# Row maxima of an attention batch: four transposes and one copy, or one transpose and four masked copies

## The chip, the cores and the metric

The kernel runs on one core of one Trainium2 chip. The core has a matrix engine (TensorE, PE in the profile, its weight loads PEld), a vector engine (VectorE, DVE), a scalar engine (ScalarE, ACT), a general engine (GpSimd, POOL) and a queue that issues transfers (SyncE, SP). Each engine works through its own list of instructions in order, and the engines wait for one another by semaphores. The metric is the time of one execution on the device in microseconds (us).

## The reference, cut to what matters

64 batches of 128 tokens of width 128 go through a cross-attention with 16 heads of depth 8 over 120 keys, and then through a mixture of experts (one shared feed-forward net and the two best of eight).

```python
q = split_heads(layernorm(x) @ Wq + bq); k, v = ...          # from ctx, 120 keys
logits = einsum('bhqd,bhkd->bhqk', q, k) / sqrt(8)
attn = softmax(logits, axis=-1)                              # 16 heads, depth 8
x = x + (attn @ v) @ Wo + bo
h = layernorm(x)
out = swiglu(h, shared) + sum over the top 2 of 8 of weight * swiglu(h, expert)
x = x + out
```

The softmax subtracts a maximum for each batch, head and query. How that maximum gets to where it is subtracted is what the change is about.

## The kernel before, in words

Two stages follow each other. The first goes over 32 pairs of batches, one `body` on each engine for a pair, and does attention, routing and the shared net. The second (from about 690 us on) runs the experts; the change does not touch it.

In the first stage the logits are made twice. `scores_of` puts them with queries on the partitions, VectorE takes the row maxima (`maximum`, L648, 16 heads for each query). Then `scores_transposed` makes them again with keys on the partitions, four banks for the four groups of four heads, and adds in the same banks a product of a constant -1 with `maxT`, which subtracts the maximum; ScalarE takes `exp` of that straight out of PSUM (`exps`, L467), and `pv` multiplies with the values. For this `maxT` must hold, in the 32 partitions of a group, for head j of the group in columns 128j to 128j+127, the maxima of that head for 128 queries. As one rounded number would not do, each maximum is split into a high and a low part (`max_split`, L370 and L372 on POOL), which lie in two of the 32 rows; the other rows are zero.

For a batch b of pair n the way is: DVE `maximum` (two halves), POOL `max_split` into `spread`, PE `max_transposed` (L992), ACT `maxT_out` (L460), PE `scores_transposed`.

The order is written by hand and software-pipelined: the body of pair n does the attention of pair n, the maxima of pair n+1 and the shared net of pair n-1 (eight steps of `gate_up`, `silu_of`, `hidden_of`, `down`). The parts that the prediction walks along are, on PE: `gate_up` 3, `max_transposed(n+1, 0)`, `down` 2, `gate_up` 4, `down` 3, a wait for `maxT_ready` of batch 0 (the bank of that transpose is used again), `x2T`, `gate_up` 5, `down` 4, `gate_up` 6 and 7, `down` 5, `max_transposed(n+1, 1)`, `router`; then, in the next body, `scores_transposed(0)`, `down` 6 and 7, a wait for `maxT_ready` of batch 1, `inputs_keys`, `pv`, a wait for the second `exps` of batch 0, `scores_transposed(1)`. On ACT: `silu` 3, `maxT_out(n+1, 0)`, `silu` 4, `xnT_out`, `silu` 5, `x_high_out`, `silu` 6 and 7, a table load for Exp (L558), `maxT_out(n+1, 1)`, `logits_out`; then `exps(0, 0)`, `router_exp`, `exps(0, 1)`, `xT_out`, `k_out`. The first stage has bodies 0 to 31; bodies 1 to 30 hold both the maxima of a next pair and the shared net of the one before. Ahead of them the first pair's maxima are made alone.

Of the kernel before, what the change touches and what calls it, by code (L numbers as in the profile page):

```python
# [9 lines left out]
ACT = mybir.ActivationFunctionType  # L10
AX = mybir.AxisListType

P = 128
# [3 lines left out]
GROUPS, IN_GROUP = 4, 4  # L17
SLOT = 32
HALF_SLOT = 16
LOW_AT = 16  # L20
BANK = 512
EXPERTS, TOP = 8, 2
INNER = 938
# [20 lines left out]

LATER = TILES_B - EXPERTS
WARM_UP, WARM_BETWEEN = 12, 14
SHAPE_CONSTS = [P, IN_GROUP, P, EXPERTS, EXPERTS, LATER, 2]
SMALL_WEIGHTS = [D, D, D, D, EXPERTS, 1, 1, 1]


def build(nc, t):
# [3 lines left out]
    with ExitStack() as ctx:  # L55
        def sb(name, shape, dt=F32):
            return ctx.enter_context(nc.sbuf_tensor(name, shape, dt))
# [4 lines left out]
        def wait_apart(eng, semaphore, value):  # L62

            eng.wait_ge(semaphore, value)
            eng.nop(nofuse=True)

        def columns(packed, widths):

            ends = [sum(widths[:n + 1]) for n in range(len(widths))]
            return [packed[:, end - width:end] for end, width in zip(ends, widths)]  # L70
# [2 lines left out]
        out = t["out"]  # L73

        shape_consts = sb("shape_consts", [P, sum(SHAPE_CONSTS)])
        ident, head_mask, before32, iota8, first_row, tile_nos, token_bits = columns(shape_consts, SHAPE_CONSTS)
        tile_no, token_of = tile_nos[0:1, :], token_bits.bitcast(I32)
        blank_rows = sb("blank_rows", [P, BLANKS, ROW])
        awake = sb("awake", [P, BANK], BF16)
# [27 lines left out]

        v_heads = [sb(f"v_heads{n}", [KEYS, 2, HEADS // 2, 3 * HALF_SLOT]) for n in range(2)]
        row_max = [sb(f"row_max{b}", [P, HEADS]) for b in range(2)]
        spread = [sb(f"spread{b}", [P, IN_GROUP * (P + 1)]) for b in range(2)]  # L110
        maxT = [sb(f"maxT{b}", [P, IN_GROUP * P], F32R) for b in range(2)]
        probsT = [sb(f"probsT{b}", [KEYS, HEADS * P]) for b in range(2)]
        oT = sb("oT", [P, 2 * 2 * P])
# [51 lines left out]
        b_max = (ring[2], ring[0])  # L165
# [167 lines left out]
        def _(pool):  # L333
# [27 lines left out]

            def max_split(n, b, first=False):

                at = spread[b][:].rearrange("p (j c) -> p j c", c=P + 1)[:, :, 0:P].rearrange("p j (g r) -> p g j r", r=SLOT)
                high, low = at[:, :, :, 0], at[:, :, :, LOW_AT]
                maxima = row_max[b][:].rearrange("p (g j) -> p g j", j=IN_GROUP)
                if not first:
                    pool.wait_ge(s["maxT_done"], 2 * n - 1 + b)
                wait_apart(pool, s["max_done"], 4 * n + 2 * b + 2)
                pool.tensor_copy(high.bitcast(F32R), maxima).then_inc(s["max_high_done"], 1)  # L370
                pool.wait_ge(s["max_high_done"], 2 * n + b + 1)
                pool.tensor_tensor(low, maxima, high, ALU.subtract).then_inc(s["max_low_done"], 1)  # L372
# [24 lines left out]
            def body(n, p, half, number):  # L397
                has_next, has_two = number != PAIRS - 1, number is None or number < PAIRS - 2
                if has_two:
                    norm1(n + 2)  # L400
                if has_next:
                    x_and_bias(n + 1, 1 - p, half + p, number == 0)
                if number != 0:
                    rows_out(n - 1)
                if has_next:
                    max_split(n + 1, 0)
                norm2(n)
                if has_next:
                    max_split(n + 1, 1)
                fill_rows(n, number == 0)  # L410
# [3 lines left out]
            pool.wait_ge(s["bo_ready"], 1)  # L414
            x_and_bias(0, 0, 0, True)
            max_split(0, 0, True)
            max_split(0, 1, True)
            pool.wait_ge(s["shape_loaded"], 16)
# [24 lines left out]
        def _(act):  # L443
# [13 lines left out]

            def maxT_out(n, b):
                act.wait_ge(s["maxT_done"], 2 * n + b + 1)
                act.activation(maxT[b][:], b_max[b][:], ACT.Copy).then_inc(s["maxT_ready"], 1)  # L460

            def exps(n, b, half):

# [51 lines left out]
            def body(n, p, half, number):  # L515
# [24 lines left out]
                if not last:  # L540
                    maxT_out(n + 1, 0)
# [17 lines left out]
                if not last:  # L559
                    maxT_out(n + 1, 1)  # L560
# [5 lines left out]

            act.wait_ge(s["pool_consts"], 5)
            act.activation(table_cue[:], minus_half[:, 0:1], ACT.Exp)
            act.wait_ge(s["minus_ones_set"], 1)
            act.activation(minus_ones[:], minus_ones32[:], ACT.Copy).then_inc(s["minus_ones_ready"], 1)  # L570
            xT_out(0)
# [6 lines left out]
            for b in range(2):  # L578
                maxT_out(0, b)
# [368 lines left out]
        def _(pe):  # L948
# [39 lines left out]

            def max_transposed(n, b):
                pe.wait_ge(s["max_low_done"], 2 * n + b + 1)  # L990
                for j in range(IN_GROUP):
                    last = pe.transpose(b_max[b][:, j * P:(j + 1) * P], spread[b][:, j * P:(j + 1) * P], ident)  # L992
                last.then_inc(s["maxT_done"], 1)

            def scores_transposed(n, p, b):

# [95 lines left out]
            def body(n, p, half, number):  # L1092
# [53 lines left out]
                if not last:  # L1146
                    max_transposed(after, 0)
# [15 lines left out]
                if not last:  # L1163
                    max_transposed(after, 1)
# [16 lines left out]
            scores_of(0, 0, 1)  # L1181
            pe.wait_ge(s["v_ready"], 1)
            max_transposed(0, 0)
            pe.wait_ge(s["maxT_ready"], 1)
            max_transposed(0, 1)
# [7 lines left out]
            n, p = PAIRS - 1, (PAIRS - 1) % 2  # L1193
# [121 lines left out]
```

## Time and profile before

| | |
|---|---|
| median of 3 runs | 1371.2 us (1371.16 to 1373.46) |
| profiled execution, its own time | 1371.08 us |
| its span in the trace | 1369.2 us |
| mean granted TensorE clock | 0.991 of full speed |
| busy: PE, PEld | 1342.3 us (98%), 1229.7 us (90%) |
| busy: DVE, ACT, POOL | 1013.9 us (74%), 824.6 us (60%), 495.1 us (36%) |
| instructions | 41941 |

The span runs from the first to the last instruction of the trace; 1.9 us of the execution's own time lie outside it. In a row of a group or of the timeline, `idle before` is the time that the engine had nothing to do just ahead of that instruction, and the arrow names whose semaphore ended it. In the timeline a row with xN holds N instructions that follow each other, and its second number is the time from the start of the first to the end of the last. Instructions of one engine overlap a little, so a start can lie ahead of the end of the row before.

### The profile page before, as it was taken

How to read it: one execution, taken by the hardware profiler on the slowest of the kernel's cores; microseconds unless marked ns; L12 is line 12 of the kernel's file. 1: busy time of each engine (PE TensorE's matmuls, PEld its weight loads, DVE VectorE, ACT ScalarE, POOL GpSimd, SP SyncE). 2: the span in 40 equal slices, each digit the busy share in tenths (PEclk: the TensorE clock that was granted, in tenths of full speed). 3: DMA queues.
4: the chain of work that ended last, by engine and by line, in shares of the span. 5: the costliest groups of instructions: out<-in, count | busy, mean ns of one | idle time of the engine just before them, and what ended most of it. 6: DMA issues, size and time to landing. Idle time of an engine off the chain costs nothing.

```text
span 1369.2 us, 41941 instructions
## 1 busy us (share of the span) xinstructions
PE 1342.3 (98%) x14212; PEld 1229.7 (90%) x14213; DVE 1013.9 (74%) x2919; ACT 824.6 (60%) x1795; POOL 495.1 (36%) x696
## 2 busy tenths in 40 slices
PE   7999999999999999999989999999999999999997
PEld 4788888888888888888789999999999999999997
DVE  5787787787877877877677777777777777777774
ACT  3657667566576675665745556555655565555553
POOL 2343443443434434434222333333333333333333
PEclk8899999999999999999999999999999999999999
DMA  5211011010110110100076766676667666767663
GB/s 169 52 36 32 25 38 30 27 36 25 34 32 25 38 29 28 36 25 27 20 146 183 201 184 196 189 201 184 197 190 201 182 199 190 201 180 200 189 201 54
DMA packets 93617, 151.75 MB, mean 111 GB/s; under 512 B 9616, under 2 KB 72848, under 8 KB 93584
## 3 DMA queue, kind: packets, MB, share of 16 engines
q1 hardware_dynamic: 69040, 133.48, 31.8%
q0 software_dynamic: 24544, 17.84, 7.7%
q8 instruction: 20, 0.33, 0.1%
q14 instruction: 13, 0.11, 0.0%
HBM read 126.07 MB, written 25.21 MB: 110 GB/s over the span
## 4 chain that ended last, share of the span: by engine, by line
PE 95%; ACT 1%; DVE 1%; issue 1%; POOL 1%; DMA 0%; POOLq 0%; DVEq 0%; ACTq 0%
PE scores L950 39%; PE b_y L1077 18%; PE ring L950 18%; PE ring L1077 9%; PE ring L1011 5%; PE ring L992 2%; PE ring L1210 1%; PE ring L1020 1%; PE ring L1026 1%; ACT probsT L467 1%; PE ring L1038 1%; PE ring L964 0%; PE ring L958 0%; POOL routed_rows L394 0%; PE b_y L950 0%
## 5 line engine op out<-in xcount | busy, mean ns | idle before, releaser
L431 POOL DMA_INDIRECT out_rows<-weighted,rows_in x142 | 220.6, 1554 | 438.7 <-DVE weighted L921 392.1
L950 PE MATMUL scores<-x_high,up_high 128*128 128x256 f32 (+1 forms) x1080 | 351.5, 326 | 1.5 <-DVE x_low L909 1.5
L594 ACT ACTIVATE silu<-scores 128x256 f32<-128x256 f32 x497 | 190.7, 384 | 218.6 <-PE scores L950 218.5
L758 DVE TENSOR_TENSOR hiddenT<-scores,silu 128x256 f32<-128x256 f32 x504 | 212.6, 422 | 133.4 <-ACT silu L594 128.9
L950 PE MATMUL scores<-x_low,up_high 128*128 128x256 f32 (+1 forms) x1080 | 303.5, 281 | 0.0
L950 PE MATMUL scores<-x_high,up_low 128*128 128x256 f32 (+1 forms) x1080 | 303.4, 281 | 0.0
L1077 PE MATMUL b_y<-down_tile,hiddenT 128*128 128x128 f32 x1904 | 293.2, 277 | 0.0
L1077 PEld LDWEIGHTS b_y<-down_tile,hiddenT 128*128 128x128 f32 x1904 | 251.4, 190 | 17.1 <-issue 17.0
L950 PEld LDWEIGHTS scores<-x_high,up_high 128*128 128x128 f32 (+1 forms) x1080 | 203.7, 189 | 1.7 <-issue 1.7
L950 PEld LDWEIGHTS scores<-x_low,up_high 128*128 128x128 f32 (+1 forms) x1080 | 204.0, 189 | 0.0
L950 PEld LDWEIGHTS scores<-x_high,up_low 128*128 128x128 f32 (+1 forms) x1080 | 201.7, 187 | 0.0
L394 POOL DMA_INDIRECT routed_rows<-rows,row_to x128 | 127.0, 992 | 194.8 <-DVE row_to L753 162.7
L777 DVE TENSOR_TENSOR up_low<-up_raw,up_high 128x476 fp32r<-128x476 f32 (+1 forms) x284 | 185.1, 652 | 13.6
L499 ACT ACTIVATE silu<-ring 128x256 f32<-128x256 f32 x217 | 83.2, 383 | 169.1 <-PE ring L950 169.1
L513 ACT ACTIVATE up_high<-up_raw 128x476 fp32r<-128x476 f32 (+1 forms) x284 | 168.2, 592 | 0.0
L648 DVE TENSOR_REDUCE row_max<-scores 128x8 f32<-128x960 f32 x128 | 147.1, 1150 | 11.8 <-PE scores L950 11.7
L950 PE MATMUL ring<-x_high,up_high 128*128 128x256 f32 (+1 forms) x465 | 150.5, 324 | 0.0
L1077 PE MATMUL ring<-down_tile,hiddenT 128*128 128x128 f32 x980 | 149.0, 274 | 0.0
L467 ACT ACTIVATE probsT<-scores 120x1024 f32<-120x1024 f32 x128 | 127.2, 1021 | 34.8 <-PE scores L950 34.0
L758 DVE TENSOR_TENSOR hiddenT<-ring,silu 128x256 f32<-128x256 f32 x217 | 91.9, 424 | 58.1 <-ACT silu L499 50.1
L950 PE MATMUL ring<-x_high,up_low 128*128 128x256 f32 (+1 forms) x465 | 130.8, 281 | 0.0
L1077 PEld LDWEIGHTS ring<-down_tile,hiddenT 128*128 128x128 f32 x980 | 130.7, 191 | 0.0
(151 smaller groups left out, 2272.3 us busy)
## 6 DMA issues: line engine op xcount, KB each, us to landing
up_raw<-in_up_all SPq DMA_DIRECT2D x72, 949.0 KB, 5.0
down_tile<-in_down_all SPq DMA_DIRECT2D x72, 512.0 KB, 7.4
rows_in<-routed_rows SPq DMA_DIRECT2D x71, 130.0 KB, 2.7
x_in<-in_x SPq DMA_DIRECT2D x32, 128.0 KB, 2.3
out_rows<-out_tile SPq DMA_DIRECT2D x32, 128.0 KB, 1.8
ctxT<-in_ctxT SPq DMA_DIRECT2D x32, 120.0 KB, 2.0
out_rows<-weighted,rows_in POOLq DMA_INDIRECT x142, 5.0
routed_rows<-blank_rows SPq DMA_DIRECT2D x8, 260.0 KB, 6.4
```

Source lines behind the costliest of these rows:

```text
L394: pool.indirect_dma_start(routed[:, :], bass.IndirectOffsetOnAxis(row_to[b][k][:, 0:1], 0), rows[:, b, k, :], None).then_inc(s["scattered" ...
L431: pool.indirect_dma_start(out[:, :], bass.IndirectOffsetOnAxis(rows_in[slot][:, h, AT_TOKEN:].bitcast(I32), 0), weighted[slot % 2][:, h, : ...
L467: act.activation(probsT[b][:, columns_], scores[0:KEYS, columns_], ACT.Exp, scale=DEPTH ** -0.5)\
L499: ins = act.activation(silu[step % 4][:], bank_[:, 0:WIDE], ACT.Silu)
L513: act.activation(up_high[n][:, pieces[piece]], up_raw[n][:, pieces[piece]], ACT.Copy).then_inc(s["high_ready"], 1)
L594: ins = act.activation(silu[step % 4][:], bank_[:, 0:WIDE], ACT.Silu)
L648: dve.tensor_reduce(row_max[b][:, half * 8:(half + 1) * 8].rearrange("p (g j) -> p g j", j=IN_GROUP), banks[:, :, 0:IN_GROUP * KEYS].rearr ...
L758: ins = dve.tensor_tensor(hiddenT[step % 4][:], bank_[:, WIDE:2 * WIDE], silu[step % 4][:], ALU.mult)
L777: dve.tensor_tensor(up_low[n][:, pieces[piece]], up_raw[n][:, pieces[piece]], up_high[n][:, pieces[piece]], ALU.subtract)\
L950: return pe.matmul(o_, l_, r_, start=start, stop=stop)
L1011: last = pe.matmul(b_pv[slot_ * SLOT:(slot_ + 1) * SLOT, (2 * b + half_) * P:(2 * b + half_ + 1) * P], v_heads[p][:, b, h // 2, second * H ...
L1077: last = pe.matmul(to[:, h * D:(h + 1) * D], hidden_[:, h * P:(h + 1) * P], down[:, step * D:(step + 1) * D], start=step == 0 and h == 0, ...
```

## The change

Before, `spread` has four blocks of 128 columns for a batch, one for each head j of the groups, and PE transposes each block into its own 128 columns of a bank of 512; ScalarE copies the 512 columns to `maxT` in one instruction. After, the high and low parts of all 16 heads lie in one block of 128 columns (32 columns for a group: heads 0 to 3 high in columns 0 to 3, low in 16 to 19), PE transposes that once, and ScalarE reads the same 128 columns four times, each time with a per-partition scale from a mask that is 1 where the partition modulo 16 is j and 0 elsewhere, into columns 128j of `maxT`. The mask is four more columns of the constants that are loaded at the start; ScalarE waits for that load ahead of its second instruction.

```diff
-LOW_AT = 16
+PARTS, PART_AT = 2, 16
-        spread = [sb(f"spread{b}", [P, IN_GROUP * (P + 1)]) for b in range(2)]
+        spread = [sb(f"spread{b}", [P, GROUPS, SLOT]) for b in range(2)]
...
-                at = spread[b][:].rearrange("p (j c) -> p j c", c=P + 1)[:, :, 0:P].rearrange("p j (g r) -> p g j r", r=SLOT)
-                high, low = at[:, :, :, 0], at[:, :, :, LOW_AT]
+                high, low = spread[b][:, :, 0:IN_GROUP], spread[b][:, :, PART_AT:PART_AT + IN_GROUP]
...
             def maxT_out(n, b):
                 act.wait_ge(s["maxT_done"], 2 * n + b + 1)
-                act.activation(maxT[b][:], b_max[b][:], ACT.Copy).then_inc(s["maxT_ready"], 1)
+                for j in range(IN_GROUP):
+                    last = act.activation(maxT[b][:, j * P:(j + 1) * P], b_max[b][:, 0:P], ACT.Copy, scale=max_mask[:, j:j + 1])
+                last.then_inc(s["maxT_ready"], 1)
...
+            act.wait_ge(s["shape_loaded"], 16)
             act.wait_ge(s["minus_ones_set"], 1)
...
             def max_transposed(n, b):
                 pe.wait_ge(s["max_low_done"], 2 * n + b + 1)
-                for j in range(IN_GROUP):
-                    last = pe.transpose(b_max[b][:, j * P:(j + 1) * P], spread[b][:, j * P:(j + 1) * P], ident)
-                last.then_inc(s["maxT_done"], 1)
+                pe.transpose(b_max[b][:, 0:P], spread[b][:].rearrange("q g r -> q (g r)"), ident).then_inc(s["maxT_done"], 1)
...
+            part[:, None] % PART_AT == np.arange(IN_GROUP),
```

On PE, from the last `down` of a body into the next one (L992 is `max_transposed`; the two rows of 120x512 are `scores_transposed(0)`), before:

```order
L1077 MATMUL b_y<-down_tile,hiddenT 128x128 x2
L992 MATMUL ring<-shape_consts,spread 128x128 x4
L950 MATMUL ring<-small_weights,xnT 128x8 x2
L202 UNCONDITIONAL_BRANCH
L202 ISA
L997 ISA
L950 MATMUL scores<-q_masked,kT 120x512 x4
L950 MATMUL scores<-maxT,minus_ones 120x512 x4
```

and with the change, at the same place (the lines count up by one to three):

```order
L1078 MATMUL b_y<-down_tile,hiddenT 128x128 x2
L994 MATMUL ring<-shape_consts,spread 128x128
L953 MATMUL ring<-small_weights,xnT 128x8 x2
L203 UNCONDITIONAL_BRANCH
L203 ISA
L998 ISA
L953 MATMUL scores<-q_masked,kT 120x512 x4
L953 MATMUL scores<-maxT,minus_ones 120x512 x4
```

Three of the four transposes are gone; nothing else on PE stands elsewhere.

On ACT, from the last `silu` of a body to the second `exps` of the next (maxT is written by `maxT_out`), before:

```order
L501 ACTIVATE silu<-ring 42x256
L558 ACT_TABLE_LOAD
L558 ACTIVATE table_cue<-minus_half 128x1
L459 REGISTER_ALU
L460 ACTIVATE maxT<-ring 128x512
L488 ACTIVATE raw_logits<-ring 128x16
L467 ACTIVATE probsT<-scores 120x1024
L493 ACTIVATE exp_logits<-logits 128x16
L467 ACTIVATE probsT<-scores 120x1024
```

and with the change:

```order
L503 ACTIVATE silu<-ring 42x256
L560 ACT_TABLE_LOAD
L560 ACTIVATE table_cue<-minus_half 128x1
L459 REGISTER_ALU
L461 ACTIVATE maxT<-ring,shape_consts 128x128 x4
L490 ACTIVATE raw_logits<-ring 128x16
L469 ACTIVATE probsT<-scores 120x1024
L495 ACTIVATE exp_logits<-logits 128x16
L469 ACTIVATE probsT<-scores 120x1024
```

One copy of 512 columns has become four of 128 that also read a column of the constants; the order around them is the same.

## Rows read from the trace of the kernel before

**Rows 1.** The page: busy time of the engines, and the chain by engine.

```profile
PE 1342.3 (98%) x14212; PEld 1229.7 (90%) x14213; DVE 1013.9 (74%) x2919; ACT 824.6 (60%) x1795; POOL 495.1 (36%) x696
...
PE 95%; ACT 1%; DVE 1%; issue 1%; POOL 1%; DMA 0%; POOLq 0%; DVEq 0%; ACTq 0%
```

**Rows 2.** Busy time by stretch: PE, PEld, DVE, ACT, POOL, clock, DMA, GB/s.

```profile
10.00:20.00 10.00, 5.39 (x50) 4.04 (x50) 7.62 (x15) 3.25 (x6) 2.45 (x7) 0.63 0.59 235
...
300.00:321.00 21.00, 20.99 (x269) 17.84 (x269) 16.55 (x58) 13.57 (x28) 8.50 (x17) 1.00 0.10 31
...
660.00:690.00 30.00, 28.51 (x353) 24.47 (x353) 19.84 (x71) 18.67 (x36) 11.22 (x20) 1.00 0.25 56
```

**Rows 3.** The chain from 300 to 345 us: start, length, engine, what.

```profile
314.08 0.44 PE ring L992 x4
...
335.14 0.44 PE ring L992 x4
```

**Rows 4.** Timeline of ACT from 300 to 323 us: start, length, what.

```profile
309.18 0.38 ACT L499 ACTIVATE silu<-ring 128x256 f32<-128x256 f32 x1 [2.52 <-PE ring L950]
309.62 0.60 ACT L460 ACTIVATE maxT<-ring 128x512 fp32r<-128x512 f32 x1
310.78 0.38 ACT L499 ACTIVATE silu<-ring 128x256 f32<-128x256 f32 x1 [0.56 <-PE ring L950]
...
313.31 0.38 ACT L499 ACTIVATE silu<-ring 128x256 f32<-128x256 f32 x1 [0.47 <-PE ring L950]
313.72 0.38 ACT L501 ACTIVATE silu<-ring 42x256 f32<-42x256 f32 x1
314.12 1.28 ACT L558 ACT_TABLE_LOAD   x1
...
315.52 0.58 ACT L460 ACTIVATE maxT<-ring 128x512 fp32r<-128x512 f32 x1
316.00 0.17 ACT L488 ACTIVATE raw_logits<-ring 128x16 f32<-128x16 f32 x1
316.20 1.02 ACT L467 ACTIVATE probsT<-scores 120x1024 f32<-120x1024 f32 x1
...
317.23 1.01 ACT L467 ACTIVATE probsT<-scores 120x1024 f32<-120x1024 f32 x1
```

**Rows 5.** Timeline of PE's weight loads (PEld), same stretch.

```profile
310.91 0.25 PEld L1038 LDWEIGHTS ring<-shape_consts,xn 128*128 128x128 f32 x2
...
318.37 0.30 PEld L950 LDWEIGHTS scores<-q_masked,kT 32*120 32x120 f32 x8 [0.20 <-ACT probsT L467]
...
322.43 0.75 PEld L950 LDWEIGHTS scores<-kT,q_masked 32*128 32x128 f32 x23 [0.20 <-DVE q_masked L640]
```

**Rows 6.** Timeline of PE's matmuls, same stretch.

```profile
308.98 0.60 PE L992 MATMUL ring<-shape_consts,spread 128*128 128x128 f32 x4
...
315.35 0.81 PE L950 MATMUL scores<-maxT,minus_ones 32*120 32x512 f32 x4
```

**Rows 7.** Timeline of DVE, same stretch.

```profile
309.94 0.60 DVE L683 TENSOR_SCALAR xn<-x,mv,rstd 128x128 f32<-128x128 f32 x2
...
320.99 1.41 DVE L640 SCALAR_TENSOR_TENSOR q_masked<-ring,small_weights,shape_consts 128x512 f32<-128x512 f32 x2
```

**Rows 8.** Groups by shape, 30 to 680 us: busy us, mean ns | idle before.

```profile
L460 ACT ACTIVATE maxT<-ring 128x512 fp32r<-128x512 f32 x62 | 36.6, 590 | 7.8 <-PE ring L992 6.3
...
L451 ACT ACTIVATE kT<-ring,small_weights 128x240 f32<-128x240 f32 x30 | 14.2, 472 | 0.0
...
L446 ACT ACTIVATE xT<-ring 128x256 f32<-128x256 f32 x30 | 11.5, 384 | 0.0
```

**Rows 9.** Timeline of ACT ahead of and in body 0, 0 to 42 us.

```profile
21.91 1.94 ACT L467 ACTIVATE probsT<-scores 120x1024 f32<-120x1024 f32 x2 [1.90 <-PE scores L950]
```

**Rows 10.** Timeline of PE's matmuls, same stretch.

```profile
18.29 1.09 PE L992 MATMUL ring<-shape_consts,spread 128*128 128x128 f32 x4 [1.02 <-POOL spread L372]
...
23.90 1.13 PE L950 MATMUL scores<-q_masked,kT 32*120 32x512 f32 x8 [0.27 <-ACT probsT L467]
```

More of the change, by code:

```diff
@@ L46 @@
 WARM_UP, WARM_BETWEEN = 12, 14
-SHAPE_CONSTS = [P, IN_GROUP, P, EXPERTS, EXPERTS, LATER, 2]
+SHAPE_CONSTS = [P, IN_GROUP, P, EXPERTS, EXPERTS, LATER, 2, IN_GROUP]
 SMALL_WEIGHTS = [D, D, D, D, EXPERTS, 1, 1, 1]
@@ L75, in build @@
         shape_consts = sb("shape_consts", [P, sum(SHAPE_CONSTS)])
-        ident, head_mask, before32, iota8, first_row, tile_nos, token_bits = columns(shape_consts, SHAPE_CONSTS)
+        ident, head_mask, before32, iota8, first_row, tile_nos, token_bits, max_mask = columns(shape_consts, SHAPE_CONSTS)
         tile_no, token_of = tile_nos[0:1, :], token_bits.bitcast(I32)
```

## The prediction

> **What bounds the kernel now.** I read the page first. PE is busy for 98% of the span and holds 95% of the chain that ended last [rows 1]. Taken at its word, this says that every transpose removed from PE shortens the run. So I went to one stretch of the first stage, where the change lies. There PE is busy 20.99 of 21.00 us, at the full 2.4 GHz [rows 2]. In the chain, the second group of four transposes of a body takes 0.44 us, and the same group stands again 21.06 us later [rows 3]: one body lasts 21.06 us, one transpose 0.11 us.
>
> A busy PE says that matmuls are under way in the modelled record, not that nothing else ends at the same time. So I read the timelines of ACT, PE and DVE side by side over one body. From `silu` 6 on, ACT has no pause: `silu` 6 is released by PE at 313.31, then come `silu` 7, the table load, `maxT_out(1)` at 315.52, the logits at 316.00, the first `exps` at 316.20 and the second, which ends at 317.23 + 1.01 = 318.24 [rows 4]. The weights of `scores_transposed(1)`, which waits for that second `exps`, load at 318.37, and the row names the `exps` as what ended its 0.20 us of idle time [rows 5]. How much room is that? In body 0 PE really waits for the same pair: the `exps` end at 21.91 + 1.94 = 23.85 [rows 9] and the matmul starts at 23.90 [rows 10], so the hand-over costs 0.05 us. PE could have gone at 318.29 and went at 318.37: ACT has 0.08 us to spare there. A little more is at the first `exps`: its scores end at 315.35 + 0.81 = 316.16 [rows 6], it starts 0.04 later, and ACT could have started it at about 316.08 (the logits of 0.17 us begun at 316.00, less the overlap of 0.10 priced below). So ACT as a whole has 0.12 + 0.08 = 0.20 us to spare from `silu` 6 to that point. PE and ACT are two almost equal paths through this third of the body, and `maxT_out(1)` is on the ACT one.
>
> The Trainium skill says in "Perfetto Trace Analysis", section "Identifying the Most-Contended Engine", that matmul busy share is a poor measure of how near TensorE is to its limit and that the share of weight loads should be read. In the row above this share is 17.84 of 21.00 us, or 85%, against 20.99 for matmuls. By matmul share the removed transposes would pay in full; by that rule PE has slack in a body.
>
> **What the change takes away.** Three of four transposes in each of 62 groups within the bodies: 3 x 0.11 = 0.33 us a group, 0.66 us a body, 20.5 us in all if none of it is lost.
>
> **What it adds: the price of a short copy.** A copy of 512 columns with a fixed scale takes 590 ns, one of 256 takes 384 [rows 8]: 0.80 ns a column, so 128 columns take 0.28 us. No row shows a scale read per partition; the nearest is `k_out`, which reads a bias per partition: 472 ns for 240 columns, where the line through the other two gives 371, so 0.10 us more. One masked copy: 0.38 us. Instructions that follow each other overlap: two `exps` of 1.02 [rows 4] take 1.94 together [rows 9], an overlap of 0.10. So four follow each other at a spacing S = 0.28 us. Bounds: 0.18 if the extra read is hidden behind the copy before, 0.38 if such copies don't overlap. I take 0.28, both rows at face value. Now the next instruction starts 4S = 1.12 us after the first of the four instead of 0.48 [rows 4], 0.64 us later, and the last copy ends 3S + 0.38 = 1.22 us after the first began instead of 0.60.
>
> The Trainium skill, "ScalarE: Activation LUTs", section "What ACT_TABLE_LOAD costs", speaks against the change: it gives 186 ns and 0.833 ns a column, about 93 ns more for each per-partition operand, and an overlap of about 93 ns. An estimate by that page is S = 0.29; the walk below would then come out near 1382 us.
>
> **Place one: the first batch of a pair.** The transposes begin at 308.98 and end 0.60 later at 309.58 [rows 6]; `maxT_out(0)` starts at 309.62 [rows 4]. With one transpose PE is done 0.33 earlier, and ACT can start right behind `silu` 3 (309.18 + 0.38, less some overlap), at about 309.5. The last of four copies ends at 309.5 + 1.22 = 310.72, and `x2T`, which waits for it because it writes the same bank, can load at 310.77. Before, it loaded at 310.91 [rows 5]; PE alone would now get there at 310.58, and VectorE's normalised rows end at 309.94 + 0.60 [rows 7], which allows 310.59. So of the 0.33 us PE keeps g = 310.91 - 310.77 = 0.14; 0.19 becomes a new wait for ACT. `silu` 4 would start at 309.5 + 4S = 310.62, before its 310.78, so nothing behind it is late. Everything up to `silu` 6 moves ahead by g.
>
> **Place two: the second batch.** One transpose instead of four puts PE 0.33 earlier still, but ACT has not moved except by g. Counted on the old clock (all minus g): `maxT_out(1)` 315.52, logits 316.64, first `exps` 316.72 instead of 316.20, second `exps` ends at 318.76, `scores_transposed(1)` loads at 318.81 instead of 318.37. That is +0.44. The transposes removed here are worth nothing, PE only waits longer: the wait for the first `exps` before `pv`, with 1.02 us each for two `exps`, lies inside the same chain. So a body gets 0.44 - 0.14 = 0.30 us longer. It is a loop-carried path: after `scores_transposed(1)` PE leads again until place one.
>
> Does VectorE make it worse? The logits that it waits for come 0.64 later while PE comes 0.44 later, so it loses 0.20 against PE. Its next delivery is `q_masked`: the first of two ends at 320.99 + half of 1.41 = 321.7, and PE loads for it at 322.43 [rows 5, 7]. There are 0.7 us of room.
>
> **Edits without a price.** The split on POOL writes as many elements as before, in another pattern, and the spread for the transposes is ready ahead of PE. ACT's new wait for the constants stands ahead of a copy that nobody needs until body 0, and PE's first transpose needs the same constants. Four more constant columns and a smaller memset lie in the start-up. If this cover failed, each would be under 1 us, once.
>
> **The start.** Ahead of the bodies and in body 0 the clock is at its lower level for a good part (0.63 granted in 10 to 20 us, with PE busy 5.39 of 10) [rows 2]; a group of four takes 1.09 us there [rows 10], and three of four are worth about 0.65. Two such groups (the second of the first pair, the second in body 0) lead straight into scores that ACT waits for, with ACT idle ahead of them (1.90 us [rows 9]). I count 2 x 0.65 = 1.3 us gained.
>
> **The sum.** 30 bodies (1 to 30) x 0.30 = +9.0, less 1.3, is +7.7 us on the execution's own 1371.1: 1379 us. The profiled execution lies 0.1 us from the median of the runs. With S from 0.26 to 0.30 a body changes by 7 x 0.02 either way (four spacings at place two, three at place one): 0.16 to 0.44 us, or 1375 to 1383 us. That is this case's own range.
>
> **Rivals.**
> (a) The per-partition read hides, S about 0.19. Then `maxT(0)` is ready by 310.50, g is 0.32 (VectorE's 310.59 binds), the second `exps` is +0.16 and PE +0.08: a body gains 0.24, 30 bodies 7.2, with the start 8.5: 1363 us. It decides the sign below S = 0.24. For it: `k_out` follows `xT_out` without a pause (0.0 idle [rows 8]). Against: the operand's 0.10 us is plain in the same row. Chance 0.10.
> (b) PE is the bound as the page reads, ACT's longer chain is hidden somewhere that I don't see: 64 groups x 0.33 = 21 us, 1350 us. For it: 98% busy. Against: 0.20 us of room for 0.64 us of more work. Chance 0.04.
> (c) Four per-partition copies don't overlap, S = 0.38: `x2T` late by 0.16, place two +0.84, a body +1.00: 1400 us. Another way there: PE's new idle time, about 0.96 us a body (0.66 of work removed and 0.30 longer), lets the granted clock fall. The stretch from 660 to 690 us argues against that: PE busy 28.51 of 30 us, 95%, at a clock of 1.00 [rows 2], and a body would have about the same share. Chance of both 0.08.
> (d) It nearly cancels, S about 0.24, or ACT's start at place one is a little earlier: 1371 us, chance 0.08.
> The forecast has 0.70.
>
> **How the numbers follow.** About 0.2%, or 2.7 us, is what can be told from no change here. Slower: 0.70 + 0.08 = 0.78. Within: 0.08. Faster: 0.10 + 0.04 = 0.14. The range goes from (a) at 1363 to 1388, somewhat past the forecast's own range for a late start at place one, and leaves out (b) and (c), 0.12.
>
> **What would show it.** Four rows of `maxT` at about 0.38 us, 1.22 us from first start to last end; 0.28 is the number to look at. At place one `x2T` waits for ACT's `maxT`; at place two PE waits about 0.7 us ahead of `scores_transposed(1)`, and the first `exps` no longer waits for PE. Bodies at about 21.36 us, PE's busy time down by up to 20 us with no gain, the expert stage as long as before. A body shorter than 21.06 with masked copies spaced 0.28 would refute the chain; a spacing under 0.24 would refute the price.

## The result, and the profile after

The changed kernel is a little faster: 1370.33 us median against 1372.91, ratio 0.9982 with a 95% interval of 0.9975 to 0.9988. Run again it gave 0.9976 (0.9967 to 0.9984). The forecast was 1379 us, a ratio of 1.006: slower. The two paths that the prediction walked along are there, and the copy of the maxima did become the bound, but at a smaller price than was put on it; and a part of the difference, from where the buffers lie, was not in the sum at all.

The page of the changed kernel, its busy times and its chain (to be read beside [rows 1]):

```profile
PE 1331.1 (97%) x14021; PEld 1208.9 (88%) x14021; DVE 1012.4 (74%) x2919; ACT 851.1 (62%) x1987; POOL 493.9 (36%) x696
...
PE 82%; ACT 11%; issue 2%; DVE 1%; POOL 1%; DMA 0%; POOLq 0%; ACTq 0%; DVEq 0%
```

PE lost 11 us of recorded busy time, ACT gained 27, and the chain that was 95% PE now runs over ACT for 11% of the span. The busy time by stretch (columns as in [rows 2]) shows the same in one body:

```profile
300.00:321.00 21.00, 20.74 (x264) 17.23 (x263) 16.34 (x57) 14.33 (x34) 8.47 (x17) 1.00 0.11 31
```

PE pauses now for 0.26 us here where it had none, at a granted clock that stays at 1.00. The timeline of ACT in the same body (start, length, what), which answers to [rows 4]:

```profile
309.09 0.38 ACT L501 ACTIVATE silu<-ring 128x256 f32<-128x256 f32 x1 [2.50 <-PE ring L953]
309.38 1.14 ACT L461 ACTIVATE maxT<-ring,shape_consts 128x128 fp32r<-128x128 f32 x4
310.38 0.41 ACT L501 ACTIVATE silu<-ring 128x256 f32<-128x256 f32 x1
...
312.92 0.39 ACT L501 ACTIVATE silu<-ring 128x256 f32<-128x256 f32 x1 [0.47 <-PE ring L953]
...
315.13 1.13 ACT L461 ACTIVATE maxT<-ring,shape_consts 128x128 fp32r<-128x128 f32 x4
316.13 0.20 ACT L490 ACTIVATE raw_logits<-ring 128x16 f32<-128x16 f32 x1
316.19 1.05 ACT L469 ACTIVATE probsT<-scores 120x1024 f32<-120x1024 f32 x1
...
317.20 1.06 ACT L469 ACTIVATE probsT<-scores 120x1024 f32<-120x1024 f32 x1
```

and PE's weight loads, which answer to [rows 5]:

```profile
310.56 0.20 PEld L1039 LDWEIGHTS ring<-shape_consts,xn 128*128 128x128 f32 x2
...
313.81 0.52 PEld L953 LDWEIGHTS ring<-small_weights,xnT 128*128 128x128 f32 x4 [0.26 <-DVE hiddenT L761]
...
318.31 0.30 PEld L953 LDWEIGHTS scores<-q_masked,kT 32*120 32x120 f32 x8 [0.49 <-ACT probsT L469]
```

Two distances tell what each place did. From `silu` 3 to `silu` 6 (place one) it was 313.31 - 309.18 = 4.13 us [rows 4] and is 312.92 - 309.09 = 3.83: a gain of 0.30. From `silu` 6 to the load for `scores_transposed(1)` (place two) it was 318.37 - 313.31 = 5.06 [rows 4, 5] and is 318.31 - 312.92 = 5.39: a loss of 0.33. The second `exps` ends at 318.26, PE loads 0.05 later and had waited: ACT leads here, as forecast. Gain and loss cancel. Each body has one copy of `oT` on ScalarE; these are the ones of body 2 and body 28, before and after:

```profile
70.60 0.58 ACT L472 ACTIVATE oT<-ring 128x512 f32<-128x512 f32 x1
...
618.42 0.58 ACT L472 ACTIVATE oT<-ring 128x512 f32<-128x512 f32 x1
```

```profile
70.38 0.58 ACT L474 ACTIVATE oT<-ring 128x512 f32<-128x512 f32 x1
...
618.52 0.58 ACT L474 ACTIVATE oT<-ring 128x512 f32<-128x512 f32 x1
```

Over these 26 bodies one took 21.07 us and takes 21.08.

So the bodies make the kernel 0.4 us slower, and the gain is elsewhere. A part of it is in the second stage, which the change does not touch and which is shorter. The transposes of routed rows in it, first and last start in the span, before and after:

```profile
L1210 PE MATMUL ring<-shape_consts,rows_in x142: 272/273/329, 710.4 to 1347.7; 128*128 128x128 f32 x142
```

```profile
L1211 PE MATMUL ring<-shape_consts,rows_in x142: 272/273/327, 712.1 to 1347.8; 128*128 128x128 f32 x142
```

637.3 us before, 635.7 after.

The two profiled executions took 1371.08 and 1371.02 us, nearly the same, though the medians are 2.6 us apart. In the changed one the granted clock fell near the end of the first stage; the same five microseconds, before and after:

```profile
650.00:655.00 5.00, 5.00 (x45) 4.75 (x47) 3.37 (x8) 3.42 (x7) 2.20 (x7) 1.00 0.00 0
```

```profile
650.00:655.00 5.00, 5.00 (x37) 4.85 (x35) 2.75 (x7) 2.59 (x8) 1.35 (x6) 0.81 0.00 0
```

From the `oT` of body 29 (639.48 and 639.61 us) to that of body 30 (663.11 and 664.65) it takes 25.04 us and not 23.63: in this execution 1.4 us went there.

### The profile page after: what moved, and what is told of

Read it like the earlier page. It is cut to its first block, busy times and chain, and to the rows that moved or that the text cites. A ratio compares the mean times of both kernels' runs of the same rounds, so it can differ in the third digit from the quotient of the medians.

```text
span 1369.2 us, 41751 instructions
## 1 busy us (share of the span) xinstructions
PE 1331.1 (97%) x14021; PEld 1208.9 (88%) x14021; DVE 1012.4 (74%) x2919; ACT 851.1 (62%) x1987; POOL 493.9 (36%) x696
## 4 chain that ended last, share of the span: by engine, by line
PE 82%; ACT 11%; issue 2%; DVE 1%; POOL 1%; DMA 0%; POOLq 0%; ACTq 0%; DVEq 0%
PE scores L953 36%; PE ring L953 15%; PE b_y L1078 14%; PE ring L1078 9%; ACT probsT L469 4%; PE ring L1012 3%; ACT L560 3%; ACT maxT L461 2%; PE ring L1211 1%; PE ring L1021 1%; PE ring L1027 1%; ACT silu L503 1%; PE ring L1039 1%; ACT exp_logits L495 1%; PE ring L994 0%
## 5 line engine op out<-in xcount | busy, mean ns | idle before, releaser
L953 PE MATMUL ring<-x_low,up_high 128*128 128x256 f32 (+1 forms) x465 | 131.0, 282 | 0.0
```

The costliest lines, as they stand in the source:

```text
L953: return pe.matmul(o_, l_, r_, start=start, stop=stop)
```

## The experiments

Ratios are to the kernel before, timed beside each. "Body" is the mean from `oT` of body 2 to `oT` of body 28 (27 in two cases); "expert stage" is from the first to the last transpose of routed rows. A star marks executions whose granted clock was 0.91 to 0.93 at the start of the expert stage (680 to 720 us); that stage is 1.5 to 1.7 us longer in them than in unstarred ones at the same addresses (below).

| kernel | ratio, 95% interval | body us | expert stage us |
|---|---|---|---|
| before, again | 1.000 (0.999 to 1.001) | 21.07 | 638.8* |
| changed kernel, again | 0.9976 (0.9967 to 0.9984) | 21.08 | 635.8 |
| four copies, transposes kept | 1.0072 (1.0055 to 1.0089) | 21.40 | 637.4 |
| change for first batch only | 0.9927 (0.9912 to 0.9941) | 20.74 | 637.8* |
| change for second batch only | 1.0040 (1.0025 to 1.0054) | 21.37 | 636.3 |
| changed, fixed scale | 0.9910 (0.9891 to 0.9928) | 20.72 | 635.7 |
| changed, one copy | 0.9913 (0.9897 to 0.9930) | 20.72 | 637.4* |
| changed, room as before | 0.9988 (0.9979 to 0.9997) | 21.08 | 637.3 |
| before, buffers moved | 0.9986 (0.9977 to 0.9995) | 21.04 | 635.9 |
| VectorE makes the second | 0.9915 (0.9899 to 0.9930) | 20.73 | 637.3* |
| the same, router later | 0.9872 (0.9857 to 0.9888) | 20.55 | 637.4* |

**ScalarE's price alone (four_copies).** All transposes are kept, the copy is cut in four.

```diff
-                act.activation(maxT[b][:], b_max[b][:], ACT.Copy).then_inc(s["maxT_ready"], 1)
+                for j in range(IN_GROUP):
+                    last = act.activation(maxT[b][:, j * P:(j + 1) * P], b_max[b][:, j * P:(j + 1) * P], ACT.Copy, scale=one_col[:, 0:1])
+                last.then_inc(s["maxT_ready"], 1)
```

> Four transposes as before, but four copies of 128 columns, each scaled by a column of ones. ScalarE's price alone. Two-path theory: place one hides it (the last copy ends 0.1 us before PE needs the bank), place two costs 0.33 us a body: bodies 21.39 us, about 1381 us, ratio 1.007. Rival, PE alone is the bound: 21.06 us a body, 1.000.

Ratio 1.0072, bodies 21.40. ACT's timeline and then PE's load, at place two:

```profile
359.81 0.38 ACT L503 ACTIVATE silu<-ring 128x256 f32<-128x256 f32 x1 [0.47 <-PE ring L955]
...
362.02 1.12 ACT L463 ACTIVATE maxT<-ring,one_col 128x128 fp32r<-128x128 f32 x4
363.01 0.20 ACT L492 ACTIVATE raw_logits<-ring 128x16 f32<-128x16 f32 x1
```

```profile
365.19 0.30 PEld L955 LDWEIGHTS scores<-q_masked,kT 32*120 32x120 f32 x8 [0.53 <-ACT probsT L471]
```

From `silu` 6 to the load: 365.19 - 359.81 = 5.38 us, 0.32 over before, though PE does all its old work. A kernel bounded by PE alone would not have noticed; this rival is out.

**The change by halves (first_only, second_only).** For one batch of each pair the old transposes, the old copy and the old `spread` stand.

```diff
+                if b in WIDE_B:                # (1,) or (0,)
+                    act.activation(maxT[b][:], b_max[b][:], ACT.Copy).then_inc(s["maxT_ready"], 1)
+                    return
...
+                if b in WIDE_B:
+                    for j in range(IN_GROUP):
+                        last = pe.transpose(b_max[b][:, j * P:(j + 1) * P], spread[b][:, j * P:(j + 1) * P], ident)
+                    last.then_inc(s["maxT_done"], 1)
+                    return
```

> The change for the first batch of each pair only; the second keeps four transposes and one copy. Two-path theory (PE leads up to silu 6, then ScalarE up to the second exps): place one keeps its gain of 0.30 us a body, place two is as before: bodies 20.77 us, 30 of them 9 us, about 1362 us, ratio 0.993. Rival, PE alone is the bound: the removed transposes give 0.33 us a body, 1361 us, which is the same here. Rival, the new copies cost their time wherever they stand: no gain, 1.000.

> The change for the second batch of each pair only; the first keeps four transposes and one copy. Two-path theory: ScalarE's chain from silu 6 to the second exps is 0.41 us longer and had 0.08 to spare at its end, the transposes removed from PE are worth nothing there: bodies 21.39 us, 30 of them 10 us, about 1381 us, ratio 1.007. Rival, PE alone is the bound: 0.33 us a body less, 1361 us, 0.993.

The first batch alone gains 10 us (0.9927), the second alone loses 5 (1.0040); a body is 0.33 us shorter and 0.30 longer. ACT, and then PE, with the change for the first batch only:

```profile
347.61 0.38 ACT L509 ACTIVATE silu<-ring 128x256 f32<-128x256 f32 x1 [2.52 <-PE ring L961]
347.89 1.13 ACT L469 ACTIVATE maxT<-ring,shape_consts 128x128 fp32r<-128x128 f32 x4
...
351.42 0.38 ACT L509 ACTIVATE silu<-ring 128x256 f32<-128x256 f32 x1 [0.47 <-PE ring L961]
```

```profile
356.48 0.30 PEld L961 LDWEIGHTS scores<-q_masked,kT 32*120 32x120 f32 x8 [0.20 <-ACT probsT L477]
```

Place one is 3.81 us instead of 4.13, place two 5.06 as before. The near-zero of the whole change is a sum of two effects of a third of a microsecond each. The half that is in the first batch beats both kernels. The second half cost less in time (5 us) than its bodies say (0.30 x 30 = 9 us); its expert stage is 1.0 us shorter than before, and the rest of the difference is not settled.

**What the per-partition scale costs (fixed_scale).** The four copies keep their size and lose the mask, so that each copy takes the maxima of all four heads.

```diff
-  ... b_max[b][:, 0:P], ACT.Copy, scale=max_mask[:, j:j + 1])
+  ... b_max[b][:, 0:P], ACT.Copy)
```

> The changed kernel with the four copies unmasked (scale fixed at 1, so that the maxima subtracted are sums over four heads); it prices the per-partition operand. If the operand is what makes a copy 0.37 us and their spacing 0.25: copies of 0.28 us at a spacing of 0.18, the next instruction 0.72 us after the first, bodies 0.26 us shorter than the changed kernel's (0.28 at place two, place one held by VectorE), about 1362 us, ratio 0.993. If the operand is hidden behind the copy before: spacing 0.25 again, ratio 0.998.

ACT at place two:

```profile
350.85 0.76 ACT L461 ACTIVATE maxT<-ring 128x128 fp32r<-128x128 f32 x4
351.48 0.21 ACT L490 ACTIVATE raw_logits<-ring 128x16 f32<-128x16 f32 x1
```

The next instruction starts 0.63 us after the first of four, against 1.00 in the changed kernel: spacings of 0.16 and 0.25. The per-partition operand costs 0.09 us each time, and it is paid for by every copy; it is not hidden.

**PE's saving with ScalarE's old cost (one_copy).** One copy reads the 128 columns four times; the mask is left out here too.

```diff
+                act.activation(maxT[b][:].rearrange("p (j q) -> p j q", j=IN_GROUP),
+                               b_max[b][:, 0:P].unsqueeze(1).broadcast_to([P, IN_GROUP, P]), ACT.Copy).then_inc(s["maxT_ready"], 1)
```

> One transpose, then one unmasked copy of 512 columns that reads the 128 columns four times (the maxima subtracted are sums over four heads). ScalarE's cost is as before, PE has three transposes less. Two-path theory: place one gives 0.32 us (VectorE's normalised rows bind next), place two only what ScalarE had to spare, 0.08 to 0.20: bodies 20.5 to 20.7 us, 1353 to 1359 us, ratio 0.987 to 0.992. Rival, PE alone is the bound: 0.66 us a body, 20.40 us, 1351 us, 0.985.

Bodies 20.72: 0.35 us gained, below both theories' figures. It is the first batch's gain and nothing for the second, exactly where the kernel with a fixed scale ends as well. So something other than ScalarE holds place two. PE's loads name it:

```profile
349.45 0.52 PEld L952 LDWEIGHTS ring<-small_weights,xnT 128*128 128x128 f32 x4 [0.26 <-DVE hiddenT L760]
```

PE gets to the router's product sooner and waits there for the hidden values of step 6, whose bank that product writes. The changed kernel shows the same 0.26 us (above); there it lies under ScalarE's chain.

**Two kernels on that wait (dve_second, router_later).** In the first, VectorE makes the second `maxT` in the pause in which it waits for the logits, so ScalarE's chain is shorter than ever. In the second, PE does the router's product after the next body's first `scores_transposed`, ScalarE copies the logits after the first `exps`, and VectorE takes the statistics of x ahead of them.

```diff
+                    dve.wait_ge(s["maxT_done"], 2 * n + 4)
+                    dve.tensor_tensor(maxT[1][:].rearrange("p (j q) -> p j q", j=IN_GROUP),
+                                      b_max[1][:, 0:P].unsqueeze(1).broadcast_to([P, IN_GROUP, P]),
+                                      max_mask.unsqueeze(2).broadcast_to([P, IN_GROUP, P]), ALU.mult).then_inc(s["maxT_ready"], 1)
...
                 scores_transposed(n, p, 0)
+                if number is None or number >= 2:
+                    pe.wait_ge(s["hidden_done"], STEPS * (n - 2) + 7)
+                if not first:
+                    router(n - 1)
```

> The change, but for the second batch VectorE makes maxT in one masked product of 512 columns, in the time in which it waits for the router's logits; ScalarE's list loses that copy. If VectorE's hidden values of step 6, which PE awaits ahead of the router, are what holds place two once ScalarE does not (0.26 us of wait in the kernel with one copy): bodies 20.70 us as there, about 1361 us, ratio 0.991. If only ScalarE's chain held place two: the second 0.33 us comes free as well, 20.40 us, about 1352 us, 0.985. If VectorE's own list becomes the bound: over 20.8 us, ratio 0.993 or more.

> As the kernel in which VectorE makes the second maxT, but PE does the router's product after the first transposed scores of the next body instead of ahead of them, ScalarE copies the logits after the first exps, VectorE takes the statistics of x first. The wait for the hidden values of step 6 then costs PE nothing. If that wait held place two: bodies 20.40 us, about 1352 us, ratio 0.985. If VectorE is the next bound: 20.7 us, ratio 0.991, and PE waits for it at q_masked or at the rank.

PE's load for the router with VectorE's `maxT`, and then, with the router moved, PE's loads and VectorE's product:

```profile
350.67 0.52 PEld L956 LDWEIGHTS ring<-small_weights,xnT 128*128 128x128 f32 x4 [0.26 <-DVE hiddenT L759]
```

```profile
347.92 0.14 PEld L1003 LDWEIGHTS ring<-shape_consts,spread 128*128 128x128 f32 x1
348.23 0.30 PEld L962 LDWEIGHTS scores<-q_masked,kT 32*120 32x120 f32 x8 [0.17 <-issue]
```

```profile
349.09 0.69 DVE L843 TENSOR_TENSOR maxT<-ring,shape_consts 128x512 fp32r<-128x512 f32 x1
```

With ScalarE relieved and the wait left in place the body stays at 20.73; with the wait passed it falls to 20.55. That points to the wait as the third bound of place two. It is not shown by itself, as the second edit also changes the order on ScalarE and VectorE. The rest down to the 20.40 that was expected did not come; a pause of 0.17 us is put to issue where the scores now follow the transpose directly, and that was not followed further. This kernel takes 1354.89 us, 0.9872 of the kernel before and 15 us less than the changed one: the fastest of this study. Giving the router's product another bank was not tried.

**The second stage (padded, before_moved, and both kernels again).** The changed `spread` is smaller, so all buffers allocated after it lie 3088 bytes lower. One kernel is the changed one with the old room; the other is the kernel before with its wide buffers allocated last and unused room of the new sizes in their place.

```diff
+        spread_room = [sb(f"spread{b}", [P, IN_GROUP * (P + 1) - 2]) for b in range(2)]      # padded
+        spread = [room[:, 0:GROUPS * SLOT].rearrange("p (g r) -> p g r", r=SLOT) for room in spread_room]
...
+            sb(f"room{b}", [P, GROUPS * SLOT])                                              # before_moved
```

> The kernel before, once more, for a second profile of it. Theory A (the 2.5 us between the medians are made in the start and by the granted clock, and change from one execution to the next): the expert stage, from the first to the last transpose of routed rows, may again be 637.3 us or 1 to 2 us off. Theory B (the change moved the addresses of later buffers, and the expert stage is 1.6 us shorter for that): 637.3 us again within 0.3. Both: ratio 1.000 within 0.001, bodies at 21.07 us.

> The changed kernel once more. Theory A: ratio about 0.998, the expert stage anywhere from 635 to 638 us. Theory B: ratio about 0.998, the expert stage 635.7 us within 0.3. Both: bodies at 21.08 us, four masked copies with the next instruction 1.00 us after the first.

> The changed kernel with the two spread buffers as large as before, so that later buffers lie where they lay. Theory B: the expert stage goes back to 637.3 us and the time to about 1372, 1.6 us over the changed kernel. Theory A: no difference from the changed kernel, ratio about 0.998. Bodies 21.08 us by both.

> The kernel before with nothing changed but addresses: the two wide spread buffers are allocated last, and unused room of the changed kernel's sizes stands in their old place, so that every other buffer lies where it lies in the changed kernel. If addresses make the expert stage 1.6 us shorter (635.7 instead of 637.3 us from first to last transpose of routed rows): 635.7 us here too, ratio 0.9988. If not, and something else of the change does it: 637.3 us, ratio 1.000. Bodies 21.07 us.

The same transposes in the padded kernel and in the moved one:

```profile
L1212 PE MATMUL ring<-shape_consts,rows_in x142: 272/273/329, 712.1 to 1349.4; 128*128 128x128 f32 x142
```

```profile
L1214 PE MATMUL ring<-shape_consts,rows_in x142: 272/273/330, 710.2 to 1346.1; 128*128 128x128 f32 x142
```

637.3 us with the old addresses and the new program, 635.9 with the new addresses and the old program; the time moves with it, 0.9988 and 0.9986. Among the executions without a star the three with the new addresses (changed, again, fixed scale) lie at 635.7 to 635.8, those with the old (before, four copies, padded) at 637.3 to 637.4, and the one between them (second batch only, half of the shift) at 636.3. The starred ones repeat the order: 638.8 with the old addresses, 637.8 with half of the shift (first batch only), 637.3 to 637.4 with the new. So addresses alone give some 1.5 us in this stage. Which buffer does it, and by what, is open. The second profile of the kernel before did not give the 637.3 of theory B: its clock was 0.91 from 700 to 720 us, so the variation of theory A exists beside the addresses. In the kernel before, the new addresses also shorten a body, from 21.07 to 21.04 us; in the changed kernel they do not (21.08 with both).

Addresses are not the whole gain. With the old ones the changed kernel is still at 0.9988 (0.9979 to 0.9997), some 1.6 us below the kernel before, with bodies of 21.08 us and an expert stage of 637.3. What remains lies outside both; the start is the candidate, and no run here shows it.

## Why the prediction was wrong, point by point

**Two paths, PE up to `silu` 6 and ScalarE from there to the second `exps`:** right for the changed kernel. Each half of the change did what it was said to do in sign and place, and four copies with nothing taken from PE cost what the walk makes of their measured spacing.

**The price of a short copy, S = 0.28:** this is the step that failed. One masked copy takes 369 ns on the mean, close to the 0.38 estimated:

```profile
L461 ACT ACTIVATE maxT<-ring,shape_consts 128x128 fp32r<-128x128 f32 x248 | 70.2, 369 | 4.6 <-PE ring L994 4.6
```

But four of them are spaced by 0.25 (316.13 - 315.13 = 1.00 us, four spacings), an overlap of 0.12 and not the 0.10 of two long `exps`. The prediction said that a body moves by 7 for 1 of this number, so 0.03 is worth 0.21 us a body, 6 us in 30 bodies. Of the 0.30 us forecast 0.09 would be left; place one took that away.

The Trainium skill gives an overlap of about 93 ns ("ScalarE: Activation LUTs", "What ACT_TABLE_LOAD costs"). The estimate from it, S = 0.29, lies on the same wrong side of the 0.25 measured. The same section adds about 93 ns for each per-partition operand. With this the 0.09 us between the spacings with and without a mask agrees.

**Place one, g = 0.14:** measured 0.30. Besides the spacing, the first copy started 0.29 us after `silu` 3 where 0.32 was assumed, and `x2T` could load 310.56 - 309.09 = 1.47 us after `silu` 3, where the walk gave 310.77 - 309.18 = 1.59 and the kernel before 1.73. The new wait for ScalarE, forecast at 0.19 us, is about 0.08: in PE's timeline `x2T` loads 310.56 - 310.04 = 0.52 us after the loads of `down` 3 begin, against 310.91 - 310.47 = 0.44 before. And it is not ScalarE's alone. With the fixed scale, where the copies end 0.4 us ahead of `x2T`, the same distance is 346.30 - 345.79 = 0.51; there `x2T` follows the end of VectorE's normalised rows by 0.12 us, as it does in the changed kernel. The copies and those rows end nearly together, so the four copies cost place one next to nothing.

**Place two, +0.44:** measured +0.33; the logits began 1.00 us after the copies, not 1.12.

**The sum, 30 x 0.30 = +9.0:** measured +0.01 a body, 0.4 us in all. For the bodies rival (d), a near cancellation at S about 0.24 with a chance of 0.08, is what came. The sign of the result hangs on more than that: 0.4 us of loss in the bodies and the forecast's own -1.3 of the start would make -0.9, and the 1.6 us of the expert stage brings it near the measured -2.6. As the start is not shown, that agreement may be luck. In the price, 0.24 was named as the turning point, and the estimate of 0.28 stood only 0.04 from it, with errors of that size in its parts. A chance of 0.78 for slower was far too much for that distance.

**The start, -1.3:** not contradicted and not shown. In three profiled executions at the old program (before, again, moved) `oT` of body 1 starts at 49.5, 50.4 and 50.5 us, in three of the new (changed, again, padded) at 49.3, 48.1 and 49.3; the means are 1.2 apart, the spread as large.

**Rivals:** PE alone fell with four_copies; copies without overlap fell with the spacing; a hidden operand fell with fixed_scale; and the clock stays at 1.00 from 300 to 321 us with PE's new pauses. The one fall near the end of the first stage, to 0.81 from 650 to 655 us, comes with a pause of 2.3 us in which PE waits for the maxima of POOL. That pause is in both kernels. The fall is in all three profiled executions of the new program (changed, again, room as before) and in one of three of the old (in the second of the kernel before, with 0.66 in the same stretch; not in its first, and not with the buffers moved). Whether the change makes it likelier is not shown; it costs 1.4 us once, not in each body.

**What the prediction put at nothing:** it expected the expert stage "as long as before", and addresses made it 1.6 us shorter, more than half of the measured gain of 2.6. **What no step had:** the wait for the hidden values of step 6, which the walk of place two on PE passed by without checking when they would be ready. It decided nothing here, since ScalarE was later still, but it would have capped rival (b) at half its gain.

## What to carry to other kernels

When the bound engine has a second path beside it with little to spare, cost a change separately at each place where the two meet, and multiply the uncertainty of each price by how often it enters: here seven spacings a body made the sign hang on 0.04 us. Cutting one copy into four is cheap where another engine's result is later anyway and dear where the copy stands in the chain, so one of two equal-looking halves may be worth keeping alone. Before a difference of a tenth of a percent is put down to an edit, look whether stages that the edit does not touch have moved too.

## What the runs showed of the hardware that I had not expected

- Short copies on ScalarE overlapped a little more than long instructions: 0.12 us for 128 columns (0.369 long, spaced 0.25), against 0.10 for two `exps` of 1.02 us.
- A stage with the same instructions ran some 1.5 us (0.2%) longer or shorter by where its buffers lie, 3088 bytes apart: 637.3 us with the old addresses, 635.7 to 635.9 with the new.
- VectorE makes the masked product of 128x512 out of PSUM in 0.69 us, less than ScalarE's four masked copies with 1.13.
